# A new order of VectorE's late work, four table pieces of the split moved, and one scale computed before eight maxima

**Profiler page.** The page is one execution under the profiler, slowest core; times in us unless marked ns, Lnnn a source line. Parts: engine busy times, 40 slices in busy tenths (PEclk is TensorE's granted clock), DMA queues, the critical chain, the costliest instruction groups (busy, mean ns, idle before and its releaser), DMA issues.

```text
span 199.1 us, 3334 instructions; the slowest of 8 cores (190.7 to 199.1 us)
## 1 busy us (share of the span) xinstructions
PE 173.6 (87%) x1218; PEld 117.5 (59%) x1218; DVE 154.1 (77%) x383; ACT 122.1 (61%) x170; POOL 36.9 (19%) x25
## 2 busy tenths in 40 slices
PE   7499989799999966999855999999949599499994
PEld 2288865444444423853524875557828499499883
DVE  0763988689999999957998687956999998977100
ACT  2349778699999949679956766969343214232000
POOL 0030000000999944062440120000000000000000
PEclk9969999999999996999997999999988999999999
DMA  5799997089900110001211010010000210200000
GB/s 159 203 318 341 331 324 248 0 245 255 344 2 7 53 48 3 0 0 38 66 32 27 0 37 19 19 38 0 0 0 3 53 39 19 80 27 3 26 3 26
DMA packets 6209, 17.11 MB, mean 86 GB/s; under 512 B 1584, under 2 KB 2992, under 8 KB 4784
## 3 DMA queue, kind: packets, MB, share of 16 engines
q1 hardware_dynamic: 5760, 16.10, 26.4%
q10 hardware_dynamic: 432, 0.79, 1.6%
HBM read 13.73 MB, written 0.52 MB: 72 GB/s over the span
## 4 chain that ended last, share of the span: by engine, by line
PE 29%; DVE 22%; ACT 8%; issue 6%; DVEq 0%; ACTq 0%
PE psum L362 14%; PE psum L568 11%; DVE one_hot L1117 5%; PE psum L554 4%; ACT embs L604 4%; DVE late L1144 3%; DVE scaled L1144 3%; ACT zone L731 2%; DVE embs L306 2%; DVE small L1113 2%; DVE small L1108 1%; ACT scaled L604 1%; DVE small L855 1%; DVE small L1003 1%; DVE small L1006 1%
## 5 line engine op out<-in xcount | busy, mean ns | idle before, releaser
L362 PE MATMUL psum<-small,embs 128*128 128x512 f16 x192 | 45.8, 391 | 3.7 <-ACT zone L731 3.7
L568 PE MATMUL psum<-embs 128*128 128x256 f16 x320 | 43.0, 280 | 3.2 <-issue 3.2
L568 PEld LDWEIGHTS psum<-embs 128*128 128x128 f16 x320 | 31.8, 100 | 7.9 <-issue 3.7
L362 PEld LDWEIGHTS psum<-small,embs 128*128 128x128 f16 x192 | 18.6, 100 | 25.8 <-ACT zone L731 5.3
L731 ACT ACTIVATE zone<-psum,small 128x512 f32<-128x512 f32 x32 | 21.2, 685 | 8.4 <-PE psum L362 8.4
L554 PE MATMUL psum<-one_hot 128*128 128x128 f16 x256 | 18.2, 226 | 6.5 <-ACT late L604 3.9
L1296 POOL TENSOR_TENSOR embs<-scaled,embs 128x1024 f16<-128x1024 f32 x8 | 17.4, 2174 | 31.6 <-ACT embs L604 24.1
L604 ACT ACTIVATE embs<-scaled 128x1024 f16<-128x1024 f32 x14 | 14.8, 1057 | 13.5 <-DVE scaled L1144 13.2
L604 ACT ACTIVATE embs<-late 128x512 f16<-128x512 f32 (+2 forms) x20 | 12.2, 630 | 17.1 <-DVE late L1144 16.3
L554 PEld LDWEIGHTS psum<-one_hot 128*128 128x128 f16 x256 | 17.1, 115 | 8.9 <-issue 4.4
L362 PE MATMUL psum<-small,late 128*128 128x512 f16 x96 | 20.9, 379 | 0.0
(11 more groups left out here) (148 smaller groups left out, 271.8 us busy)
## 6 DMA issues: line engine op xcount, KB each, us to landing
embs<-in_down SPq DMA_DIRECT2D x4, 1024.0 KB, 20.7
embs<-in_up SPq DMA_DIRECT2D x4, 1024.0 KB, 12.9
one_hot<-small SPq DMA_DIRECT2D x32, 64.0 KB, 2.0
zone<-in_wg SPq DMA_DIRECT2D x1, 1024.0 KB, 10.4
zone<-in_wu SPq DMA_DIRECT2D x1, 1024.0 KB, 11.4
zone<-in_wd SPq DMA_DIRECT2D x1, 1024.0 KB, 14.6
zone<-in_wq SPq DMA_DIRECT2D x1, 512.0 KB, 8.9
late<-small SPq DMA_DIRECT2D x16, 32.0 KB, 1.9
```

The costliest lines, as they stand in the source:

```text
L362: last = pe.matmul(dst, stat(s, k), mov(m, k), start=(n == 0), stop=(n == 3 * ks - 1))
L568: last = pe.matmul(bank(UP_BANK[c % 2])[:, 0:D], g_s[:, c % 2, m, i, :], up_w(w, i), start=(i == 0 and (m, w) == HALVES[0]), stop=(i == NI ...
```

**Old kernel.**

| what | value |
|---|---|
| measured, median of 3 (lowest to highest) | 207.21 us (207.09 to 207.72) |
| the profiled execution: its own time, span of its slowest core | 200.86 us, 199.1 us |
| spans of the 8 cores | 190.7 to 199.1 us |
| TensorE matmul busy, x instructions | 173.6 us (87%) x1218 |
| VectorE busy | 154.1 us (77%) x383 |
| ScalarE busy | 122.1 us (61%) x170 |
| GpSimd busy | 36.9 us (19%) x25 |
| chain that ended last, shares | PE 29%; DVE 22%; ACT 8%; issue 6% |

**Reference program.**

```python
x = x + attn(layernorm(x))                 # chunked linear attention
h = layernorm(x)
q = h @ Wq.T                               # 4 heads, 2 halves
sx, ix = top_k(sim[0], 8); sy, iy = top_k(sim[1], 8)
scores, pk = top_k(sx[..., :, None] + sy[..., None, :], 8)
indices = (ix * 128 + iy)[pk]              # into 4096 experts
w = silu(h . down_embed[indices]) * softmax(scores)
experts = sum(w * up_embed[indices])
mlp = silu(h @ Wg.T) * (h @ Wu.T) @ Wd.T
x = x + mlp + experts
```

**Modification.** Four things change together. VectorE computes the down table's second scale (`root_scales(DN...)`, and the release `dn_scales`) before `top8_halves(3)` and not behind it. ScalarE splits down pieces 5, 6 and 7 after blocks 15, 20 and 22 (they were after 12, 16 and 19), and several other places in its and TensorE's order move by a block or two. In VectorE's late list `product(0)` and `product(1)` come before `largest_of_up(2)` and `build(2)`, `build(2)` comes behind `g_lo(1)`, `build(5)` comes before the last cuts of chunk 0, and the two whole items of chunk 1 are now numbered, and done, before chunk 0's last cuts. TensorE puts scatters behind the second and third quarters of chunk 0 where it had put two behind the fourth.

```diff
@@ -214,7 +214,6 @@
         FOLD_BANK = (6, 7, 0, 1)
         WARM_UP = 19
 
-        LATE_BUILDS = 5
         UP_BANK = (2, 3)
         DOWN_BANK = (6, 3)
         TABLE_BANK = 5
@@ -252,26 +251,29 @@
 
 
         DOWN_AFTER, TABLES_AFTER = (7, 19), 10
-        DOWN_SUM_AFTER, UP_SUM_AFTER = 2, 17
-        UP_PIECE_AFTER = (19, 20, 21, 24, 27, 29, 30, 31)
-        SCATTER_AFTER = (15, 15, 18, 19, 20, 22, 26, 28)
-        SCATTERS_AFTER_UP = (0, 0, 0, 2)
+        DOWN_SUM_AFTER, UP_SUM_AFTER = 2, 18
+        UP_PIECE_AFTER = (19, 19, 21, 22, 24, 26, 28, 29)
+        SCATTER_AFTER = (15, 15, 17, 18, 20, 21, 25, 27)
+        SCATTERS_AFTER_UP = (0, 1, 1, 0)
+        THIRD_AFTER = 28
         EXP_AFTER = 6
         H_AFTER = (1, 2)
-        DOWN_PIECE_AFTER = (3, 5, 8, 12, 16, 19)
-        UP_SQUARES_AFTER = (10, 14)
+        DOWN_PIECE_AFTER = (3, 5, 8, 15, 20, 22)
+        UP_SQUARES_AFTER = (10, 15)
         KEEP_AFTER = (16, 17, 19, 19, 21, 23)
 
 
 
         EARLY = 6
         ITEMS = [(n // 4, n % 4, range(0, NI // 2)) for n in range(EARLY)]
-        ITEMS += [(0, n, range(NI // 2 + h * NI // 4, NI // 2 + (h + 1) * NI // 4)) for h in range(2) for n in range(4)]
-        ITEMS += [(1, n, range(0, NI)) for n in (2, 3)] + [(1, n, range(NI // 2, NI)) for n in (0, 1)]
-
-        THIRD, LAST_CUT, WHOLE, ALL_WHOLE = EARLY, EARLY + 4, EARLY + 8, len(ITEMS)
+        ITEMS += [(0, n, range(NI // 2, 3 * NI // 4)) for n in range(4)]
+        ITEMS += [(1, n, range(0, NI)) for n in (2, 3)]
+        ITEMS += [(0, n, range(3 * NI // 4, NI)) for n in range(4)]
+        ITEMS += [(1, n, range(NI // 2, NI)) for n in (0, 1)]
+
+        THIRD, WHOLE, LAST_CUT, ALL_WHOLE = EARLY, EARLY + 4, EARLY + 6, len(ITEMS)
         ITEMS += [(c, e, range(0, NI)) for c in range(2, NCHUNK) for e in range(4)]
-        BUILD_AFTER = (ALL_WHOLE - 1, ALL_WHOLE + 1, ALL_WHOLE + 3)
+
 
 
         def g_part(part, k):
@@ -792,14 +794,18 @@
                 for n, at in enumerate(UP_SQUARES_AFTER):
                     if i == at:
                         table_squares(4 + n)
-                if i in UP_PIECE_AFTER:
-                    up_hi_piece(UP_PIECE_AFTER.index(i))
+                for m, at in enumerate(UP_PIECE_AFTER):
+                    if i == at:
+                        up_hi_piece(m)
                 for n, at in enumerate(KEEP_AFTER):
                     if i == at:
                         keep_late(n)
                         g_hi(n)
-
-            for k in range(EARLY, len(ITEMS)):
+                if i == THIRD_AFTER:
+                    for k in range(THIRD, WHOLE):
+                        g_hi(k)
+
+            for k in range(WHOLE, len(ITEMS)):
                 g_hi(k)
 
 
@@ -1131,9 +1137,8 @@
                     dve.wait_ge(sem("z_out"), NI // 2)
                 if k == THIRD:
                     dve.wait_ge(sem("z_out"), 3 * NI // 4)
-                if k == LAST_CUT:
+                if k == WHOLE:
                     dve.wait_ge(sem("z_out"), NI)
-                if k == WHOLE:
                     dve.wait_ge(sem("emb_lo"), NDOWN)
                 if before(k) >= 0:
                     dve.wait_ge(sem("g_hi"), before(k) + 1)
@@ -1191,13 +1196,13 @@
             hidden(6)
             top8_best(2)
             hidden(7)
-            top8_halves(3)
             link = chained("dn_chain")
             dve.wait_ge(sem("e_summed"), 1)
             root_scales(DN, 1, link, bank(TABLE_SUM_BANK[0])[:, 0:1])
             link(dve.tensor_scalar(col(Z_IN), col(pw + DN), 1.0 / (X_SCALE * W_SCALE), None, ALU.mult))
             link(dve.tensor_scalar(col(PROB), col(rp + DN), 16 / P_SCALE, None, ALU.mult))
             dve.sem_inc(sem("dn_scales"), 1)
+            top8_halves(3)
             top8_pairs(3)
             top8_best(3)
             ranks()
@@ -1218,61 +1223,84 @@
             link(dve.scalar_tensor_tensor(col(MLP_OUT), col(MLP_OUT), 8 / W_SCALE, col(pw + WD_), ALU.mult, ALU.mult))
             add_mlp(0)
             build(1)
+            product(0)
+            product(1)
             largest_of_up(2)
             dve.wait_ge(sem("up_largest"), 2)
             dve.tensor_tensor(col(SQUARES + 6, 2), col(SQUARES + 6, 2), col(SQUARES + 6, 2), ALU.mult).then_inc(sem("up_largest"), 1)
             dve.wait_ge(sem("up_largest"), 3)
             dve.wait_ge(sem("squares"), 9)
             dve.tensor_reduce(col(mx + UP), col(SQUARES + 4, 4), AX_X, ALU.add).then_inc(sem("upw_squared"), 1)
-            build(2)
-            product(0)
-            product(1)
+            product(2)
+            g_lo(0)
             link = chained("upw_chain")
             dve.wait_ge(sem("e_summed"), 2)
             root_scales(UP, 1, link, bank(TABLE_SUM_BANK[1])[:, 0:1])
             link(dve.tensor_scalar(col(EXP_OUT), col(pw + DN), 1.0 / 16, None, ALU.mult))
             link(dve.scalar_tensor_tensor(col(EXP_OUT), col(EXP_OUT), 1.0 / W_SCALE, col(pw + UP), ALU.mult, ALU.mult))
             dve.sem_inc(sem("upw_scales"), 1)
-            product(2)
-            g_lo(0)
             product(3)
             g_lo(1)
+            build(2)
             build(3)
             up_lo_piece(0)
-            up_lo_piece(1)
             g_lo(2)
             product(4)
             g_lo(3)
+            up_lo_piece(1)
+            add_mlp(1)
             product(5)
-            add_mlp(1)
             up_lo_piece(2)
             build(4)
+            g_lo(4)
             up_lo_piece(3)
-            g_lo(4)
+            for k in range(THIRD, WHOLE - 1):
+                product(k)
             g_lo(5)
+            product(WHOLE - 1)
             up_lo_piece(4)
             up_lo_piece(5)
-            product(6)
-            product(7)
-            product(8)
-            product(9)
-            g_lo(6)
-            g_lo(7)
+            build(5)
+            for k in range(THIRD, WHOLE):
+                g_lo(k)
+            product(10)
+            product(11)
             up_lo_piece(6)
-            g_lo(8)
-            g_lo(9)
             up_lo_piece(7)
-            for k in range(LAST_CUT, len(ITEMS)):
-                product(k)
-                if k not in (LAST_CUT, ALL_WHOLE):
-                    g_lo(k - 1)
-                if k == ALL_WHOLE - 1:
-                    g_lo(k)
-                if k in BUILD_AFTER:
-                    build(LATE_BUILDS + BUILD_AFTER.index(k))
-                if k in (ALL_WHOLE + 1, ALL_WHOLE + 5):
-                    finish(ITEMS[k][0] - 2)
-            g_lo(len(ITEMS) - 1)
+            product(12)
+            product(13)
+            g_lo(10)
+            g_lo(11)
+            g_lo(12)
+            product(14)
+            g_lo(13)
+            product(15)
+            g_lo(14)
+            product(16)
+            g_lo(15)
+            product(17)
+            g_lo(16)
+            g_lo(17)
+            product(18)
+            product(19)
+            g_lo(18)
+            build(6)
+            finish(0)
+            product(20)
+            g_lo(19)
+            product(21)
+            g_lo(20)
+            build(7)
+            product(22)
+            g_lo(21)
+            product(23)
+            g_lo(22)
+            finish(1)
+            product(24)
+            g_lo(23)
+            product(25)
+            g_lo(24)
+            g_lo(25)
             finish(NCHUNK - 2)
             finish(NCHUNK - 1)
```

**Predicted.** TensorE waits for a chain through VectorE and ScalarE, and from about 90 us nearly full VectorE sets the last chunks' start. 2.8 + 3.4 = 6.2 us, less about 0.5 us, gave 201.5 us, range 197.5 to 205.5.

**Outcome.** The edit saved 3.3% of the run time.

The kernel after takes 200.29 us and the kernel before 207.05 us, medians of ten runs each. The ratio is 0.967, with a 95% interval of 0.952 to 0.982. The medians alone don't secure a gain of 2%, since the interval reaches 0.982; compared within one level of the clock, no execution of after is as long as the shortest of before.

What follows compares the result with a forecast made beforehand.

Steps and rivals of the forecast that it cites:

- the scale: Down table's second scale 3.0 us earlier: VectorE's 2.78 us wait for tables behind block 10 goes, late part starts 2.8 us earlier.
- VectorE's list bounds the late part: From about 90 us VectorE is nearly full and sets when the last two chunks may start.
- its idle time is what comes back: VectorE, 90 to 173 us: same work, so only idle time and slowed builds return, 3 to 4 of some 8 us.
- the two gains: Up to chunk 2: 2.8 us from the earlier scale plus 3.4 us from the new order, summed to 6.2 us.
- the products put first would end the blocks 5 us sooner: Before the third scatter: the 3.94 us wait for the first product goes; blocks finish 5 us or more sooner than by scale alone.
- chunk 0's last quarter: TensorE's wait before chunk 0's last quarter gets longer, taking about 0.5 us off the gain.
- from chunk 2 on TensorE keeps what is won: From chunk 2's start at 173 us TensorE runs without a stop, so the earlier start is kept to the end.

**Why the prediction was right, and where it was wrong.**

The forecast was 201.5 us (197.5 to 205.5), faster at 90%; measured were 200.29 us, a ratio of 0.967 (0.952 to 0.982). The direction holds. That the median lies so near the forecast is partly luck: five of ten executions of after took 192.6 to 196.2 us, below the whole range, five took 204.4 to 205.0 us, and none is near 201.5. Some of the steps behind the number don't hold either.

**The main cause.** Between block 3 of the down product and the start of chunk 2 of the up product TensorE, ScalarE and VectorE waited for each other, and each half of the change, the scale moved up and the new order, brings more than half of the gain by itself. This is shown by single cores near full clock, whose median span is 196.1 us before, 191.4 us with only the scale moved, 192.2 us with only the new order, and 189.9 us with both. The scale ends VectorE's wait for the tables (2.78 us before) and TensorE's before block 7 (3.12 us); the order ends VectorE's waits for ScalarE (5.3 us in four places), though in the kernel after with the up pieces put back, where 2.8 us of such waits return, the median core near full clock loses only 0.3 us. On cores at a mean clock of 0.85 the scale is worth nothing, and the whole change and the order alone are both about 2.5 us shorter than before. There the blocks behind which ScalarE makes the pieces of the up table matter: with these alone put back the kernel took 206.4 to 207.4 us and not 204.8 us, and with them alone moved in the kernel before 205.8 to 206.7 us against 207.3. Which part of the order brings its share near full clock isn't shown.

**What part a low clock and slowed rows have in it.** Two of the eight profiled cores of the kernel before lost nothing to a low clock behind the waits before block 7 and before the third scatter, and had no slowed one-hot compare. They start chunk 2 after 100.1 and 100.2 us, the median core after 105.1 us, and the median core of the kernel after does so after 96.8 us. So of these 8.3 us about 5 are losses that strike some cores and not others, and about 3.4 go beyond the best case of before. Extra matmuls in the two waits, which kept the clock up behind the first, made the median core near full clock 2.0 us shorter.

**Right: VectorE's list bounds the late part, and its idle time is what comes back.** The estimate was 3 to 4 us of some 8 us idle. From the first build's compare to the low part that frees chunk 2, VectorE needed 83.0 us before and 79.8 us after; its idle time in it fell from 8.2 to 5.3 us. That is 3.1 us (2.9 of them idle time), with the same work and three rows slowed by GpSimd in each. With the up pieces made late again, the first up product came 3.8 us sooner after block 3 than in the kernel after, and chunk 2 still started at 97.5 us: the end of the blocks doesn't bound it on that core.

**Right in kind, too small in size: the scale.** It was to start the late part 2.8 us sooner. On the slowest core the tables were transposed 20.4 us after block 3 before and 16.1 us after, 4.3 us sooner (3.4 us on the median core), as the slow matmuls of block 7 (2.74 us, where six take 1.47 us) and the slower MLP product behind them went too. With the scale moved alone the kernel took 196.2 and 197.4 us near full clock, 4 us less than before, and the median core 4.7 us less.

**Wrong: the two gains don't add.** The sum took 2.8 us for the scale and 3.4 us for the order. Near full clock each alone is worth more (4.7 and 3.9 us) and both together only 6.2: the sum had each term too small and left out that they overlap by 2.4 us, two errors that nearly cancel. Beside the new order the scale brings the tables forward by 3.1 us (19.3 us after block 3 on the median core with the order alone, 16.2 us with both), the first scatter by 1.4 us and chunk 2 by 1.9 us. GpSimd's table pieces 3 and 4, back to back from 83.0 to 87.3 us, fall on the first build, whose compare then takes 2.28 us and not 0.42 us. TensorE waits 2.00 us for the rows, and VectorE waits 3.9 us in all for scatters, where it waited 1.7 us before. With GpSimd's piece 3 made earlier the slowed compare and most of the wait went, and the time stayed at 193.7 us (the median core gained 0.7 us), since the piece then slowed the picking of experts: this is where some of the sooner start goes, but not the only place it can go.

**Wrong: the products put first would end the blocks 5 us sooner.** The wait of 3.94 us before the third scatter did go. But the first up product came 68.6 us after block 3 before and 67.3 us after (68.0 and 65.7 us on the median core), with the scale's 4.3 us in it. The rest went to the new waits before the first scatter (2.00 us) and before the first up product (2.74 us, for ScalarE, which now makes the up pieces there). That it was the pieces is shown: with them at their old blocks the median core near full clock has its first up product after 62.0 us, 6.0 us sooner than before. The move of the two products alone gained nothing: 207.1 to 207.8 us with cores at 0.85, and a median core near full clock of 197.6 us against 196.1, because TensorE then waited 4.02 us for a sum that VectorE computes behind them.

**Wrong, without weight: chunk 0's last quarter.** It was to wait about 0.5 us longer. Its wait fell from 2.95 to 0.40 us. The order of the items isn't the reason: with the old item order TensorE doesn't wait there at all, and the kernel took 193.2 to 194.0 us.

**Half right: from chunk 2 on TensorE keeps what is won.** From chunk 2 to the end the slowest core takes 25.7 us before and 25.7 us after. But four of the eight cores of the kernel after take 27.3 or 27.4 us: behind a wait of 1.95 us before chunk 2 the granted clock of core 5 was 0.57 on average from 163 to 166 us.

**Not seen: one chip, two clocks.** The profile before had no core at 0.85, while most timed executions of before did. There TensorE has no idle time before block 7, and the scale is worth nothing (206.9 to 207.3 us alone, as before). The gain is 6.9 us near full clock and 2.5 us at 0.85, and the measured 6.8 us is the difference of two medians that mix the two kinds. The forecast took its gain of 5.7 us from a profile of the first kind and subtracted it from 207.2 us, a time of the second.

**Open.** Near full clock no single part of the new order, taken back alone, cost more than 0.3 us on the median core (down pieces 188.9 us, item order 189.9, up pieces 190.2, against 189.9), and the new places of the up pieces alone gave 1.2 us. So there the parts stand in for one another, and which pair suffices wasn't tried. The order alone has no timed execution near full clock, only the spans of 18 cores (188.3 to 195.3 us).

**What to carry to other kernels.**

When one engine is nearly full and three others feed it in fixed orders, look at the whole stretch up to the next release, not at the one wait that went: moving ScalarE's pieces alone took three waits of 4.6 us in all out of VectorE's list, but another grew from 0.66 to 3.23 us, and the median core got 1.2 us shorter. Gains of two moves on the same chain don't add: what the second brings forward meets the next wait. Compare cores at the same granted clock before a difference is read as the change's; an execution in which two cores are at a low clock still has six to compare.

**What the runs showed of the hardware.**

The granted clock has a third level here, beside 1.2 and 2.4 GHz. In the kernel with the scale alone, core 6 holds 0.81 in every window of 10 us from 40 to 190 us, with 1.00 up to 30 us and 0.99 or more from 190 us; six matmuls of 128x512 take 1.75 us there and 1.46 us at 1.00, on core 5 of the kernel before. The Trainium skill (TensorE: Matmul & The Clock Gate, "Seeing it yourself") states a peak-current limit that takes a whole die to 13/16 of 2.4 GHz. As an estimate from that figure the level would be 0.8125, and the trace agrees with 0.81. It doesn't agree with the whole die: of the 76 executions whose clocks are known, 55 had cores at the low mean, always in the pairs 0 and 1, 2 and 3, 4 and 5, 6 and 7, and in 31 of them a single pair (only cores 2 and 3 in 11). Cores 0, 1, 4 and 5 alone had it in the profiled execution with the scale put back, with 0.98, 0.97, 0.99 and 0.97 on the other four, and all eight had it in two executions. Here the measurement decides: it comes in pairs of cores as well.

Apart from that, the clock fell to half (1.2 GHz; the granted clock of core 5 of the kernel before is 0.50 from 76 to 79 us) behind some waits of TensorE of about 1.9 us and more, and not behind all. In one and the same execution of the kernel before, a wait of 2.09 us before block 7 left the six matmuls at 1.47 us on cores 1 and 6 and was followed by 2.48 us on core 7. That, the waits themselves and a start of block 3 that differs by 2.8 us made the cores of that execution differ by 8.4 us. TensorE of core 6 of before (span 190.7 us):

```profile
72.31 1.47 PE L362 MATMUL psum<-small,embs 128*128 128x512 f16 x6 [2.09 <-ACT zone L731]
...
99.95 1.10 PE L554 MATMUL psum<-one_hot 128*128 128x128 f16 x16 [2.02 <-ACT late L604]
```

Its waits are 1.0 and 1.9 us shorter than core 5's, and the clock holds behind both. The 1.9 us have their own reason: the one-hot compare ahead of the first product takes 3.15 us on core 5, beside a piece of GpSimd's, and 1.22 us on core 6. All cores run the same program.

A compare of a build or a table split on VectorE takes 1.9 us longer when a piece of GpSimd's falls wholly on it (2.28 for 0.42 us, 3.15 for 1.22 us, 3.17 for 1.28 us); the GpSimd piece itself takes 2.1 us. Where the piece had only its last 0.4 us to go, the compare took 0.66 us for 0.42. A float32 maximum of one input beside such a piece took 2.28 us, and 2.27 us alone. The Trainium skill (SBUF — State Buffer, "SBUF: two separate sides") states that the two engines share a port pair as an exclusive lock, held for a whole instruction. The rows agree with a wait for the end of the piece, and with no slowing in proportion.
